# Row maxima of the attention scores sent to the query stacks by single-value transfers

## What was changed

The transpose of mall on TensorE, the copy with scale -1 on ScalarE and the tile mT go. SyncE waits for mall itself and issues eight transfers for a step, one for each column of mall: 128 values of four bytes, one from each partition, to 128 neighbouring columns of one partition of the query stack. The sign moves to the constant row of the key stack, which now holds -1. The semaphore of the row counts 128 for a step and not 32, and VectorE waits for the row of two steps earlier before it overwrites mall. The plan that gives out PSUM banks no longer counts the transpose.

```diff
--- before.py
+++ after.py
@@ -56,7 +56,6 @@
 LAST_LEAD = 2
 FIRST_LEAD = 10
 LAG = 3
-RING = ("mx", "mt", "ct", "fa", "fb")
 CT_LATER = 2
 HALF1 = 3
 EARLY = 4
@@ -330,7 +329,7 @@
                 ve = max(ve, te + 200) + 400
                 free[shared["dm", *s[1:]][0]] = ve + 200
             continue
-        if kind not in ("sx", "sxd", "mx", "mt", "ct", "fa", "fb", "dm"):
+        if kind not in ("sx", "sxd", "mx", "ct", "fa", "fb", "dm"):
             continue
         shared[s] = tuple(sorted(free, key=lambda i: free[i])[:2 if kind in ("sx", "sxd") else 1])
         te = max(te, *(free[i] for i in shared[s]))
@@ -392,7 +391,7 @@
     "ld": [],
     "mx": [("mx_done{}", 1), ("mx_red", 1)],
     "mr": [("m_all", 1)],
-    "mt": [("m_turned", 1), ("m_neg", 1)],
+    "mt": [],
     "dm": [],
     "dn": [("down2_done", 1), ("ffn_added", 1)],
     "sx": [("s_done0", 1), ("s_done1", 1), ("p_exp0", 1), ("p_exp1", 1)],
@@ -503,7 +502,6 @@
         qs_early = sb("qs_early", [P, 4, BLK], F32R, early, RIGHT)
         cmask = sb("cmask", [P, BLK], F32, early, RIGHT)
         junk = sb("junk", [P, 4, BLK], BF16, early, RIGHT)
-        mT = sb("mT", [2 * TPB, 2, P], F32R, early, RIGHT)
         mxp = sb("mxp", [P, 2, 2 * TPB, NB], F32, early, RIGHT)
         mall = sb("mall", [P, 2, 2 * TPB], F32, early, RIGHT)
 
@@ -551,7 +549,7 @@
 
         def wait_row(eng, s):
 
-            eng.wait_ge(S[f"m_row{s % 2}"], 32 * (s // 2 + 1))
+            eng.wait_ge(S[f"m_row{s % 2}"], 128 * (s // 2 + 1))
 
         def last(kind):
             return before(None, (kind,))
@@ -612,7 +610,7 @@
 
         bank_free = {"T": "T_lo", "qT": "T2_lo", "oT": "T2_lo", "xT": "T2_lo", "proj": "z_done", "down": "res_done",
                      "out": "nat_free", "wo": "nat_free", "v": "nat_free", "d1": "nat_free",
-                     "mx": "mx_red", "mt": "m_neg", "ct": "cx_norm", "fa": "fin_lo", "fb": "fin_sum",
+                     "mx": "mx_red", "ct": "cx_norm", "fa": "fin_lo", "fb": "fin_sum",
                      "dm": "ffn_added", "f1": "h2_raw", "sx": "p_exp{}", "sxd": "p_exp{}"}
 
 
@@ -728,10 +726,11 @@
                 elif step[0] == "mt":
                     _, j, p = step
                     s = TURN[j, p]
-                    wait(sp, "m_neg", step)
-                    for e in range(2):
-                        sp.dma_start(qs[s % NSTK][64 * e + ROWS - 1:64 * (e + 1), :].bitcast(F32),
-                                     mT[TPB * e:TPB * (e + 1), s % 2, :].bitcast(F32)).then_inc(S[f"m_row{s % 2}"], 16)
+                    wait(sp, "m_all", ("mr", j, p))
+                    for c in range(2 * TPB):
+                        row = 64 * (c // TPB + 1) - 1
+                        sp.dma_start(qs[s % NSTK][row:row + 1, tiles(c % TPB)].bitcast(F32), mall[:, s % 2, c:c + 1])\
+                            .then_inc(S[f"m_row{s % 2}"], 16)
                 elif step[0] == "fb":
                     _, j, i = step
                     wait(sp, "fin_sum", step)
@@ -918,12 +917,6 @@
                     rows = slice(64 * e, 64 * e + ROWS - 1)
                     pe.matmul(bank_of(step)[:, 0:w], qs[slot][rows, tiles(i)], k_stack(j, p)[rows, c * BLK:c * BLK + w],
                               start=True, stop=True).then_inc(S[f"mx_done{e}"], 1)
-                elif kind == "mt":
-                    _, j, p = step
-                    wait(pe, "m_all", ("mr", j, p))
-                    wait_bank(pe, step)
-                    pe.transpose(bank_of(step)[0:2 * TPB, 0:P], mall[:, TURN[j, p] % 2, :], ident[:])\
-                        .then_inc(S["m_turned"], 1)
                 elif kind in ("sx", "sxd"):
                     _, j, p, kt = step
                     slot = TURN[j, p] % NSTK
@@ -1092,17 +1085,6 @@
                         wait(act, "nat_done", ("d1", b - 1, 1))
                     act.activation(hT2[:, HI, m, :], hr2[:, f % 2, :], ACT.Copy).then_inc(S["h2_hi"], 1)
 
-                elif kind == "mt":
-                    _, j, p = step
-                    s = TURN[j, p]
-                    if s == 0:
-
-                        wait(act, "nat_free", last("out"))
-                    wait(act, "m_turned", step)
-                    if s >= 2:
-                        wait_row(act, s - 2)
-                    act.activation(mT[:, s % 2, :], bank_of(step)[0:2 * TPB, 0:P], ACT.Copy, scale=-1.0)\
-                        .then_inc(S["m_neg"], 1)
                 elif kind in ("sx", "sxd"):
                     _, j, p, kt = step
                     g = at["s_done0", step] - 1
@@ -1395,7 +1377,7 @@
                     s = TURN[j, p]
                     wait(dve, "mx_red", before(step, ("mx",)))
                     if s >= 2:
-                        wait(dve, "m_turned", ("mt", *STEPS[s - 2]))
+                        wait_row(dve, s - 2)
                     dve.tensor_reduce(mall[:, s % 2, :], mxp[:, s % 2, :, 0:j + 1], AX_X, ALU.max).then_inc(S["m_all"], 1)
                 elif kind == "ct":
                     _, j, p = step
@@ -1587,7 +1569,7 @@
         "b_o1": a["L1_attn_W_o_b"],
         "ident": np.eye(P, dtype=f32),
         "head_mask": np.where(lanes[:, None] // DH == lanes[None, :] // DH, f32(0.5), f32(0.0)),
-        "pad": np.tile((np.arange(PAD) == PAD - 1).astype(f32)[None, :, None], (HEADS, 1, T)),
+        "pad": np.tile(-(np.arange(PAD) == PAD - 1).astype(f32)[None, :, None], (HEADS, 1, T)),
         "causal": np.where(keys > lanes[:, None], f32(NEG), f32(0.0)),
     }
     nc = bacc.Bacc("TRN2", target_bir_lowering=False, num_devices=1)
```

## The program it belongs to

```python
q = (x @ W_q.T).reshape(b, s, N_HEADS, HEAD_DIM).transpose(0, 2, 1, 3)
c_kv = x @ W_dkv.T
k = (c_kv @ W_uk.T).reshape(b, s, N_HEADS, HEAD_DIM).transpose(0, 2, 1, 3)
v = (c_kv @ W_uv.T).reshape(b, s, N_HEADS, HEAD_DIM).transpose(0, 2, 1, 3)
scores = jnp.einsum('bhqd,bhkd->bhqk', q, k)
scores = jnp.where(causal, -jnp.inf, scores)
attn = jax.nn.softmax(scores / np.sqrt(HEAD_DIM).astype(np.float32), axis=-1)
ctx = jnp.einsum('bhqk,bhkd->bhqd', attn, v).transpose(0, 2, 1, 3).reshape(b, s, d)
return ctx @ W_o_w.T + W_o_b
```

## Where the time went without the edit

| | |
|---|---|
| median of 3 runs | 845.28 us (843.78 to 846.51) |
| profiled execution | 846.04 us, span 844.3 us |
| PE busy | 792.6 us (94%) |
| DVE busy | 655.1 us (78%) |
| ACT busy | 442.0 us (52%) |
| attention's scores and products | about 400 to 844 us |
| DMA packets | 27874, of them under 512 B 3216 |

### Profiler output for the unedited kernel

One profiled execution on the slowest core, in us unless ns is written; L12 is line 12 of the kernel. 1 busy time (PEld: TensorE's weight loads), 2 busy tenths in 40 slices (PEclk: granted clock), 3 DMA queues, 4 the chain that ended last, 5 costly groups with the idle time before them and its releaser, 6 DMA issues.

```text
span 844.3 us, 16638 instructions
## 1 busy us (share of the span) xinstructions
PE 792.6 (94%) x5944; PEld 547.7 (65%) x5944; DVE 655.1 (78%) x1576; ACT 442.0 (52%) x946; POOL 232.3 (28%) x286
## 2 busy tenths in 40 slices
PE   4889999999897999998899999999999999999997
PEld 4678888898786888885655556555554555555545
DVE  4777876668667676767689998999999899999733
ACT  4341423323333232322277766777776677777884
POOL 0665755535344252422111111111010000000021
PEclk9899999999899899999999999999999999999999
DMA  9600000003021222652333331344443043111101
GB/s 318 236 1 2 0 2 0 1 1 120 1 80 46 75 75 76 163 149 75 113 77 88 76 76 52 83 109 109 103 111 74 25 102 78 40 27 26 26 2 52
DMA packets 27874, 60.60 MB, mean 72 GB/s; under 512 B 3216, under 2 KB 11920, under 8 KB 26704
## 3 DMA queue, kind: packets, MB, share of 16 engines
q1 hardware_dynamic: 27792, 59.54, 25.3%
HBM read 44.71 MB, written 18.74 MB: 75 GB/s over the span
## 4 chain that ended last, share of the span: by engine, by line
PE 45%; DVE 4%; issue 2%; ACT 1%; DMA 0%; ACTq 0%; DVEq 0%
PE bank L958 17%; PE bank L919 7%; PE pairA L919 4%; PE pairB L919 4%; PE bank L936 3%; DVE mxp L1385 2%; PE pairB L936 2%; PE pairA L936 2%; PE bank L576 2%; ACT pr L1120 1%; DVE junk L1391 1%; PE pairB L576 1%; PE bank L967 1%; PE pairA L967 0%; DVE cx L1418 0%
## 5 line engine op out<-in xcount | busy, mean ns | idle before, releaser
L958 PE MATMUL bank<-pr,vv 128*32 128x256 f32 (+1 forms) x2304 | 164.3, 373 | 2.0 <-ACT cxT L1130 2.0
L1120 ACT ACTIVATE pr<-bank 128x512 f32<-128x512 f32 (+3 forms) x268 | 139.0, 544 | 51.7 <-PE bank L936 47.7
L1545 POOL TENSOR_SCALAR_AFFINE_SELECT pr<-pr 128x256 f32<-128x256 f32 x128 | 50.6, 406 | 375.4 <-ACT pr L1120 375.1
L1120 ACT ACTIVATE pr<-pairA 128x512 f32<-128x512 f32 (+3 forms) x192 | 101.3, 545 | 28.1 <-PE pairA L936 24.4
L1385 DVE TENSOR_REDUCE mxp<-bank 128x1 f32<-128x512 f32 x167 | 112.1, 683 | 4.7 <-PE bank L919 4.4
L958 PEld LDWEIGHTS bank<-pr,vv 128*32 128x32 f32 x2304 | 65.8, 109 | 69.8 <-issue 31.1
L1120 ACT ACTIVATE pr<-pairB 128x512 f32<-128x512 f32 (+3 forms) x180 | 95.6, 542 | 21.9 <-PE pairB L936 18.3
L1385 DVE TENSOR_REDUCE mxp<-pairB 128x1 f32<-128x512 f32 x109 | 73.3, 683 | 3.5 <-PE pairB L919 3.3
L1385 DVE TENSOR_REDUCE mxp<-pairA 128x1 f32<-128x512 f32 x108 | 72.7, 683 | 2.3 <-PE pairA L919 2.1
L1391 DVE CUSTOM_DVE_ANT_0 junk<-bank,cmask 128x256 bf16<-128x256 f32 (+3 forms) x120 | 59.6, 511 | 9.0 <-PE bank L919 8.1
L1500 POOL TENSOR_TENSOR hT<-hr,hT 128x512 fp32r<-128x512 f32 x36 | 46.5, 1292 | 69.2 <-ACT hT L1029 69.2
(11 more groups left out here) (222 smaller groups left out, 1802.0 us busy)
## 6 DMA issues: line engine op xcount, KB each, us to landing
scr_k<-qks SPq DMA_DIRECT2D x24, 256.0 KB
qs_early<-scr_q SPq DMA_DIRECT2D x44, 126.0 KB
scr_q<-qks SPq DMA_DIRECT2D x18, 256.0 KB
ks_late<-scr_k SPq DMA_DIRECT2D x12, 384.0 KB
ks<-scr_k SPq DMA_DIRECT2D x8, 512.0 KB
ks_late<-scr_k SPq DMA_DIRECT2D x8, 512.0 KB
qs_late<-scr_q SPq DMA_DIRECT2D x20, 126.0 KB
ks<-scr_k SPq DMA_DIRECT2D x8, 256.0 KB
```

Of the source, the lines that this page charges most:

```text
L958: mm = pe.matmul(bank[0][32 * c:32 * c + 32, lo - hf * 2 * P:2 * P], vv[:, kt, 2 * p + e, :], pr[:, g % 4, e, lo:(hf + 1) * 2 * P], start= ...
L1120: act.activation(pr[:, g % 4, e, off:], bank_of(step, e)[:, off:], ACT.Exp, scale=QK_SCALE)\
L1545: pool.affine_select(out=square, in_=square, compare_op=ALU.is_ge, fill=0.0, base=0, pattern=[[0, 2], [1, P]], channel_multiplier=-1).then ...
```

## Measured

Run time stayed within half a per cent, down by 0.38%.

The changed kernel takes 842.42 us (839.79 to 845.13, 10 runs) against 845.14 us (843.55 to 849.04, 10 runs) for the kernel before on the same chip. The ratio is 0.9962, with a 95% interval of 0.9948 to 0.9976, so 2.0 to 4.4 us were gained.

A forecast was written before the change was run, and what follows sets the result against it. The prediction took TensorE to set the pace from 440 to 790 us. It summed 845.3 - 7.5 (transposes) + 1.5 (first rows and output stores) = 839.3 us, with a range of 833 to 852.

The forecast's parts named there:

- TensorE bounds the attention, so work taken off it shortens the kernel: From 440 to 790 us: TensorE sets the pace, busy 48.74 of 50 us in one stretch, 49.88 in another.
- Each of the 32 transposes is worth 0.20 to 0.27 us, 6.4 to 8.7 us together: TensorE's stream: each removed transpose frees 0.20 us (next weight load's start) to 0.27 us (one matmul's duration).
- A PSUM bank comes free as well: PSUM: removing the transposes frees a bank 32 times; no time was put on it.
- A step's eight transfers take 5.0 us to issue, against 9 us or more between steps, so the queue keeps up: SyncE's queue: eight issues at 0.63 us a step, in place of two taking 1.3 us, fit between steps.
- The strongest way to a slower kernel: SyncE's queue: 1.2 us an issue, 9.6 us a step, makes TensorE wait; about 863 us; slower had chance 0.22.
- At the end nothing is lost: Last step: issues run from 815.4 to 820.4 us, landing about 822; before, scores started at 823.7.
- 1 to 2 us are lost to first rows, stack loads and output stores in one queue: SyncE's queue: first rows share it with stack loads and staging, output stores stand behind eight issues; 1 to 2 us lost.

## Review

### Why the prediction was right in direction, with a gain about twice too large

The main cause of the gain: TensorE, which sets the pace in most of the attention, has 32 transposes less in its stream, and the PSUM banks that they held go to the scores and the products for maxima. The attention, from the first to the last copy of a step's context out of PSUM, took 404.00 us before and 399.63 after. With the transposes gone but the banks still given out as if they were there, it took 401.79 us: 2.2 us for the transposes and 2.2 us for the banks. The timed runs of that kernel had a ratio of 0.9997 (0.9982 to 1.0013) to the kernel before, at a lower mean granted clock (median 0.986 against 0.990); at 0.990 alone they were 1.8 us faster. ScalarE's copies behind the transposes went with them, and no run takes the two apart. All in all the change gave 842.42 us, a ratio of 0.9962 (0.9948 to 0.9976); 839.3 us was predicted, with a range of 833 to 852.

- *TensorE bounds the attention, so work taken off it shortens the kernel.* Right in part of the steps. Between the context copies 20 and 25, where TensorE is busy all but 0.07 of 100.7 us, the change gained 1.03 us in five steps; between copies 16 and 19, where VectorE is busy 46.1 of 47.8 us, 0.02 us in three; from copy 27 to 31 nothing.
- *Each of the 32 transposes is worth 0.20 to 0.27 us, 6.4 to 8.7 us together.* This term was too large, by its count. Seven transposes stand between copies 20 and 26, and there their removal gave 1.46 us, 0.21 each, as predicted, and 1.48 us with the old order of banks. The 23 others between the first and the last copy gave 0.73 us in all with the old banks, and 0.62 us lost at one stack load is taken off in this. In most of their steps the time that a transpose left didn't reach the copies; what took it up was not traced. Adding one is cheaper than removing one is worth: with every transpose done twice the attention grew by 2.01 us, 0.063 us each, and by 0.11 each between copies 20 and 26. Why these two differ stays open.
- *A PSUM bank comes free as well.* It was named and given no number, though it carried about half of what was gained in the attention: 2.16 us between the changed kernel and the one with the old order of banks. One of the waits, 0.31 us of a product for maxima for a bank that ScalarE was still reading, was there with the old order and not with the new; from it come 0.4 of the 0.7 us by which these two kernels part between copies 26 and 27. The other waits were not followed one by one. The errors in this term and in the transposes' went opposite ways, so that the sum came nearer than its terms did. How much a bank decides was also seen with the transposes kept and squeezed into the new order: the attention then took 408.52 us.
- *A step's eight transfers take 5.0 us to issue, against 9 us or more between steps, so the queue keeps up.* The cost was right: 0.60 us each by the median, 4.99 us for a step. The strongest way to a slower kernel, 1.2 us an issue, didn't come about. The spacing was wrong: in the kernel before, the transposes at 518.54 and 525.19 us stand 6.7 us apart, and the changed kernel needs 7.3 us to issue a row and the four stack loads behind it. There the queue fell behind.
- *At the end nothing is lost.* Right for the row of maxima. The last maxima were ready at 809.5 us, the eight issues ran from 809.54 to 814.52, and the scores of that step started at 817.8. Context copies 27 to 31 start 5.82 to 5.83 us earlier than before, so nothing changed among them.
- *1 to 2 us are lost to first rows, stack loads and output stores in one queue.* The size was nearly right: against a kernel with no transposes and two transfers of fixed zeros a step, 0.94 us in the attention, of which 0.84 in one step. There a group of stack loads started at 531.1 and not at 524.5 us, behind output stores and two rows of eight issues, and TensorE's next weight load waited 1.0 us for it. For the row itself TensorE waited 0.4 us in all. With the transposes kept, the eight transfers cost 0.13 us and no such wait appeared there.
- *Behind the last step* the sum had no term. The end of the kernel, from copy 31 on, was 1.93 us longer: the last output tile waited 2.44 us for the landing of an output store, and 0.57 us before. The kernel with two transfers of zeros had the same wait, 2.37 us. Added up from the traces, 5.31 us for transposes and banks, less 0.94 for the transfers and 1.93 at the end, are 2.44 us, near the 2.7 us by the medians; the prediction had 7.5 - 1.5 = 6.0. With four output tiles the wait was gone from the trace and the timed ratio didn't move (0.9965), so how often it comes, and why the store lands later, isn't settled.

### What to carry to other kernels

Price a small instruction on a full engine by what moves when it is removed, step by step, and not by its duration times its count: here 0.21 us held for seven transposes, and little of it reached the copies for the others. Ask also what the instruction holds: the banks of the transposes were worth as much as the transposes. And when one transfer becomes four in a shared queue, look for the load that stands behind it, not only for the reader of the transfer.

### What was not expected of the hardware

- A transfer of 128 single values, one from each partition into one row, took no longer to issue (0.60 us) than a transfer of four rows of 512 bytes (0.63 us), and landed in 2.1 us.
- A transpose of 128 x 8 values shows a duration of 0.27 us, but the next one started 0.11 us later.
- The landing of an output store had a median of 1.7 us and a maximum of 4.1 us.
- The attention of two programs that differ only in their output tiles agreed to 0.05 us, while the untouched part in front of them varied by 3 us between executions.
